# Two-layer gated cross-attention with experts on one core: the next layer's keys and values inside the fused stage's steady part, the residual on VectorE

## The chip, the cores and the metric

The kernel runs on 1 core of one Trainium2 chip. A core has five engines with a queue each: TensorE (PE; its weight loads are listed apart as PEld), VectorE (DVE), ScalarE (ACT), GpSimd (POOL) and SyncE (SP, which only starts transfers here). The metric is the device time of one execution in microseconds (us). It is measured over several runs and once with a profile, whose trace gives every instruction its start and duration.

## What is computed

`x` has 128 sequences of 64 tokens with 128 features (8192 tokens), `ctx` the same shape. Four steps follow each other, each with a residual and a gate:

```python
x = x + tanh(g_xattn[0]) * xattn0(layernorm(x), ctx)   # 16 heads of 8, softmax, output projection Wo, bias bo
x = x + tanh(g_ffn[0])   * experts(layernorm(x))       # 8 experts, the 2 best of each token, gelu
x = x + tanh(g_xattn[1]) * xattn1(layernorm(x), ctx)   # one head; keys = ctx @ Wk + bk, values = tanh(ctx @ Wv + bv)
x = x + tanh(g_ffn[1])   * quantised_ffn(layernorm(x))
```

The keys and values of `xattn1` depend on `ctx` alone, not on `x`. So they can be made at any time before the third step. All sums are in float32.

## The kernel before

Four stages run one after the other, with a barrier between them: `layer0` (the fused stage: first attention, router, splitting of the expert weights, and keys and values of the second attention), `experts`, `layer1_attention`, `layer1_ffn`. The change touches `layer0` alone.

**Tiles and steps.** The tokens are 64 tiles of 128 (two sequences each), in 16 supers of four. A Python loop over s (super) and j (0 to 3) is unrolled; t = 4s + j is the step. Every engine has a loop of its own over the same steps, and inside a step each engine's work is written out by hand, one line after another. This is the order in which its queue executes; semaphores make it wait for the others. In step t, different tiles are at different places:

- scores of tiles t and t+1 (TensorE, L545, when j is even), their mask (VectorE, L931), the largest value (L974), its subtraction (GpSimd, L333);
- transposes of tile t-2's probs (TensorE, L694, into the two banks `ps_pt`), exponentials (ScalarE, L447);
- attention of tile t-3 (L669 into `ps_o`), reciprocal and heads (VectorE, L939, L947), transpose of the heads (L704, into `turn`, a part of the bank `ps_o`), copy (ScalarE, L451);
- output of tile t-4: three products into `turn`: `x` itself by the identity (L675), a one by `bo` (L676), heads by `wo` (L677); ScalarE copies the sum back to `x_sb` (`updated_x`, L440, semaphore `y_sb`);
- tile t-5: statistics (L951) for the second layernorm; per super then `token_rows` (L460), transposes of these rows (L620), router (L629), and for each chunk of 8 tiles, in steps j=0 to 2 of an even super, the choice of two experts and each token's place (`first_choice`, `second_choice`, `places`), and one super later `gates`;
- GpSimd scatters the rows of tile t-20 to their experts: two indirect transfers a tile (L359), 16 a chunk, from t = 20 to 83. A chunk starts when its rows, places and gates are there.

For the next super TensorE transposes x and ctx at j=0, makes keys at j=1 (L565, spread by ScalarE, L369), queries and values at j=2 (L569, L574, the latter into the bank `ps_1`).

**The tail.** Steps 64 to 87 have no scores any more. The keys and values of the second attention are made there, in the 16 steps of the table `NEXT_SLOTS`. ctx is loaded a second time and transposed once more (L582, ScalarE copies it, L427), TensorE makes keys (L589) and values (L593) in the banks of the scores, ScalarE adds the keys' bias (L433), VectorE the values' bias (L990), ScalarE takes tanh (L419), SyncE stores both. SyncE also writes a padding behind each expert's rows (L176), once `ends` is there. `place_tables` (27 small instructions in a chain on VectorE) stands at t = 75 and works out which rows and which expert each of the 39 tiles of the experts stage takes; `gates` of the last chunk stands at t = 76.

```python
    NEXT_SLOTS = (65, 66, 67, 68, 69, 70, 71) + tuple(range(75, 84))
    PADS_AT, TABLES_AT = 8, 75
```

The stage ends when the last scatters and stores have landed.

## Time and profile before

| | us |
|---|---|
| median of 3 runs (1010.76 to 1012.17) | 1011.23 |
| the profiled execution | 1010.69 |
| its span (what the trace covers) | 1009.0 |
| the fused stage in it, to the first load of the experts stage | 485.4 |
| a pair of supers (317.00 to 363.55) | 46.55 |

Share of the whole span in which each engine was busy: TensorE 79%, its weight loads 62%, VectorE 72%, ScalarE 63%, GpSimd 58%. These shares mix four stages; for the change only those inside the fused stage matter, and there those of the steady part and of the tail apart. Matmuls overlap, so the cost of one on TensorE is read as the distance from its start to the start of the next, not as its duration. The granted clock is given as a share of 2.4 GHz: 0.5 is the lower level, 1.2 GHz, and a value between is a mean over both.

### The profile page before, as it was taken

The page shows a single profiled execution, that of the slowest core. Times are in us where ns is not written, and L with a number is a line of the kernel's source. Part 1 is how long each engine was busy: PE and PEld are TensorE (multiplying, and loading weights), DVE is VectorE, ACT ScalarE, POOL GpSimd, SP SyncE. Part 2 cuts the span into 40 slices and gives each one's busy share as a digit, 9 for nine tenths or more (in the row PEclk, how much of TensorE's full clock was granted, in tenths as well). Part 3 has the DMA queues.
Part 4 walks back from the last instruction along what each step waited for, and adds up shares of the span by engine and source line. Part 5 has one row for each costly group of instructions (what it writes and reads, how often), then busy time and mean ns, then how long its engine had stood idle before and what let it go on. Part 6 is the DMA issues. An engine that isn't in the chain of part 4 may idle for free. (4 is left out here: it accounts for less than half of the span.)

```text
span 1009.0 us, 20033 instructions
## 1 busy us (share of the span) xinstructions
PE 799.0 (79%) x6861; PEld 622.5 (62%) x6864; DVE 729.9 (72%) x1640; ACT 634.8 (63%) x1290; POOL 583.3 (58%) x588
## 2 busy tenths in 40 slices
PE   5389999999999998965599999999962688364155
PEld 2267777777777777754488888888741466222144
DVE  4757686767777685462388888888834899689988
ACT  5345666666666653544377777777742688499583
POOL 3144337677777768456056767766674884298500
PEclk9679999999999998887699999999985899657756
DMA  8111612212122220578466777676727733000023
GB/s 227 50 32 55 108 54 64 84 49 100 67 65 78 61 75 26 178 234 285 169 241 237 252 248 248 237 246 244 253 84 240 233 108 116 24 0 1 0 61 107
DMA packets 96532, 132.17 MB, mean 131 GB/s; under 512 B 19616, under 2 KB 70256, under 8 KB 90416
## 3 DMA queue, kind: packets, MB, share of 16 engines
q1 hardware_dynamic: 87168, 111.73, 34.2%
q0 software_dynamic: 9120, 18.91, 5.5%
q8 instruction: 56, 0.92, 0.4%
q14 instruction: 44, 0.36, 0.1%
q10 hardware_dynamic: 144, 0.26, 0.1%
HBM read 86.59 MB, written 44.18 MB: 130 GB/s over the span
## 5 line engine op out<-in xcount | busy, mean ns | idle before, releaser
L1730 POOL DMA_INDIRECT m_results<-e_y,e_to x156 | 165.2, 1059 | 95.2 <-ACT e_y L1769 57.2
L333 POOL TENSOR_TENSOR a_probs<-a_probs,a_top 128x1024 f32<-128x1024 f32 x64 | 121.8, 1903 | 128.5 <-DVE a_top L974 128.0
L359 POOL DMA_INDIRECT m_tokens_to<-r_rows,r_place x128 | 125.2, 978 | 41.3 <-issue 33.8
L1745 ACT ACTIVATE e_h<-e_ps_h,e_bias 128x512 f32<-128x512 f32 x156 | 108.4, 695 | 44.0 <-PE e_ps_h L1791 39.9
L1835 DVE TENSOR_TENSOR e_hp<-e_h,e_hp 128x512 fp32r<-128x512 f32 x156 | 111.1, 712 | 5.4
L1833 DVE CAST e_hp<-e_h 128x512 fp32r<-128x512 f32 x156 | 76.8, 492 | 41.3 <-ACT e_h L1745 37.4
L440 ACT ACTIVATE x_sb<-a_ps_o 128x128 f32<-128x128 f32 x64 | 17.7, 277 | 130.8 <-DVE a_heads L947 129.7
L939 DVE RECIPROCAL a_rsum<-a_ps_o 128x16 f32<-128x16 f32 x64 | 16.3, 255 | 97.9 <-PE a_ps_o L677 91.2
L931 DVE TENSOR_TENSOR a_probs<-a_ps_s,a_mask 128x1024 f32<-128x1024 f32 x64 | 77.9, 1217 | 9.9 <-PE a_ps_s L545 9.4
L974 DVE TENSOR_REDUCE a_top<-a_probs 128x16 f32<-128x1024 f32 x64 | 77.5, 1210 | 0.6
L1630 DVE TENSOR_REDUCE d_hpeak<-d_hid 128x1 f32<-128x2048 f32 (+1 forms) x36 | 70.6, 2039 | 9.8 <-ACT d_hid L1549 9.8
L694 PE MATMUL a_ps_pt<-ident,a_probs 128*128 128x128 f32 x512 | 75.2, 296 | 0.0
L669 PE MATMUL a_ps_o<-a_vals,a_probs_t 128*64 128x18 f32 x2048 | 72.2, 213 | 1.7 <-ACT a_heads_t L451 1.7
L669 PEld LDWEIGHTS a_ps_o<-a_vals,a_probs_t 128*64 128x64 f32 x2048 | 65.9, 139 | 12.3 <-issue 9.8
L447 ACT ACTIVATE a_probs_t<-a_ps_pt 128x512 f32<-128x512 f32 x128 | 70.4, 598 | 4.3 <-PE a_ps_pt L694 4.3
L1787 PE MATMUL e_ps_h<-e_xt,e_weights 128*128 128x512 f32 x156 | 66.2, 424 | 5.0 <-DMA e_weights<-m_weights_to 5.0
L694 PEld LDWEIGHTS a_ps_pt<-ident,a_probs 128*128 128x128 f32 x512 | 65.5, 154 | 0.4 <-POOL a_probs L333 0.4
L1791 PE MATMUL e_ps_h<-e_xt,e_weights 128*128 128x512 f32 x156 | 61.9, 397 | 0.0
L1788 PE MATMUL e_ps_h<-e_xt,e_weights 128*128 128x512 f32 x156 | 61.8, 396 | 0.0
L1800 PE MATMUL e_ps_y<-e_hp,e_weights 128*128 128x512 f32 x156 | 61.0, 391 | 0.0
L1798 PE MATMUL e_ps_y<-e_hp,e_weights 128*128 128x512 f32 x156 | 60.9, 391 | 0.0
L1799 PE MATMUL e_ps_y<-e_hp,e_weights 128*128 128x512 f32 x156 | 60.8, 390 | 0.0
(296 smaller groups left out, 2039.1 us busy)
## 6 DMA issues: line engine op xcount, KB each, us to landing
e_weights<-m_weights_to SPq DMA_DIRECT2D x39, 1024.0 KB
e_rows<-m_tokens_to SPq DMA_DIRECT2D x39, 264.0 KB, 3.8
a_ctx_in<-in_ctx_dram SPq DMA_DIRECT2D x32, 256.0 KB, 2.9
m_weights_to<-r_parts SPq DMA_DIRECT2D x8, 1024.0 KB, 4.8
c_two<-m_results SPq DMA_DIRECT2D x3, 1536.0 KB, 15.8
m_keys_t<-a_spread SPq DMA_DIRECT2D x16, 256.0 KB, 3.3
m_values<-a_probs SPq DMA_DIRECT2D x16, 256.0 KB, 4.2
c_keys_t<-m_keys_t SPq DMA_DIRECT2D x16, 256.0 KB, 2.7
```

Source lines behind the costliest of these rows:

```text
L333: pool.tensor_tensor(probs[:, j], probs[:, j], top[:, j].unsqueeze(2).broadcast_to([P, HEADS, SEQ]), ALU.subtract).then_inc(shifted, 1)
L359: pool.indirect_dma_start(tokens_to, bass.IndirectOffsetOnAxis(ap=place[:, k, q:q + 1], axis=0), rows[:, c % RING, q % CT, k, :], None).th ...
L447: act.activation(probs_t[:, j % 2, 4 * h:4 * h + 4, :], ps_pt[h][:], ACT.Exp).then_inc(pt_sb, 1)
L669: mm = pe.matmul(ps_o[SEQ * b:SEQ * b + SEQ, cols], probs_t[:, (j + 1) % 2, gr, SEQ * b:SEQ * b + SEQ], vals[(t - 3) // QUAD % 2][:, (j + ...
L694: mm = pe.transpose(ps_pt[h][:, k, :], probs[:, (j + 2) % 4, 8 * h + 2 * k:8 * h + 2 * k + 2] .rearrange("p j k -> p (j k)"), ident[:])
L931: dve.tensor_tensor(probs[:, j].rearrange("p (i k) q -> p i k q", i=BANDS), ps_s[:, :, j % 2], mask[:].unsqueeze(1).unsqueeze(1).broadcast ...
L974: dve.tensor_reduce(top[:, j], probs[:, j], AX_X, ALU.max).then_inc(top_ready, 1)
L1630: dve.tensor_reduce(hpeak[:, e, column:column + 1], h, AX_X, op).then_inc(hpeak_ready, 1)
L1730: pool.indirect_dma_start(results, bass.IndirectOffsetOnAxis(ap=to[:, v, r:r + 1], axis=0), y[:, v, r], None).then_inc(sent[v], 16)
L1745: act.activation(h[:, c], ps_h[c][:], ACT.Gelu_apprx_tanh, bias=bias[:, n % ROWS, c:c + 1]).then_inc(h_sb, 1)
L1833: dve.tensor_copy(hp[:, c, 0], h[:, c]).then_inc(h_hi, 1)
L1835: dve.tensor_tensor(hp[:, c, 1], h[:, c], hp[:, c, 0].bitcast(F32), ALU.subtract).then_inc(h_lo, 1)
```

## The change

- **Keys and values of the next layer** are made from the ctx that the steady part transposes anyway (`ctx_t`), super by super: values at j=1 (TensorE `next_values`, into the bank `ps_pt[0]`), their bias on VectorE at the head of j=2, keys at j=2 (`next_keys`, into `ps_1`), their bias on ScalarE at j=2, tanh at j=3, stores by SyncE. TensorE's values of the present layer move from j=2 to j=3 for that, VectorE's part of them behind the maximum, and one of four `token_rows` from j=2 to j=3. The second load and transposing of ctx, `NEXT_SLOTS` and all of the tail's work on keys and values are gone. They have two small buffers of their own each in place of eight borrowed ones.
- **Residual**: the product L675 goes; VectorE adds `turn` from PSUM to `x_sb`. ScalarE's `updated_x` goes.
- **Bias**: GpSimd splits `bo` once into three bf16 parts in three rows; a product of bf16 ones with these 65 rows replaces the float32 product L676.
- **Tail**: `ends` is written at t = 75, `place_tables` moves to t = 76, behind the gates of the last chunk. The eight paddings are issued after all stores, four by SyncE and four by ScalarE.

```diff
-    keys1 = spread[:].rearrange("p u k t -> p (u k) t")
-    values1 = probs[:].rearrange("p j (h k) c -> p (j h) (k c)", h=2)
+    keys1 = sb("n_keys1", [P, 2, ST], F32)
+    values1 = sb("n_values1", [P, 2, QUAD, DM], F32)
-    NEXT_SLOTS = (65, 66, 67, 68, 69, 70, 71) + tuple(range(75, 84))
-    PADS_AT, TABLES_AT = 8, 75
+    ENDS_AT, TABLES_AT = 75, 76
...
     @block.sync
...
+            if s:
+                store_keys(s - 1)
+                store_values(s - 1)
...
+        store_keys(SUPERS - 1)
         store_values(SUPERS - 1)
+        sp.wait_ge(ends_ready, 1)
+        for e in range(0, EXPERTS, 2):
+            padding_of(sp, e)
...
     @block.gpsimd
...
+        def bias_parts():
+            pool.memset(ones_row[:], 1.0).then_inc(bias_step, 1)
+            pool.memset(bias_row[:], 0.0).then_inc(bias_step, 1)
+            pool.tensor_copy(bias_hi[:], bo[0:65]).then_inc(bias_step, 1)
+            pool.wait_ge(bias_step, 3)
+            pool.tensor_tensor(bias_rest[:], bo[0:65], bias_hi[:], ALU.subtract).then_inc(bias_step, 1)
...
+                if t == 1:
+                    bias_parts()
...
     @block.scalar
...
-        def updated_x(t):
-            act.wait_ge(o_ps, t - 2)
-            act.wait_ge(o_sb, min(t - 2, TILES))
-            act.activation(x_sb[:, t - 4], turn, ACT.Copy).then_inc(y_sb, 1)
...
-                if there(t - 4, TILES):
-                    updated_x(t)
                 if there(t - 2, TILES):
                     exponentials(t, j)
                 if there(t - 3, TILES):
                     copy_heads(t)
...
+                if j == 2 and there(s, SUPERS):
+                    if s == 0:
+                        act.wait_ge(kv_in, 64)
+                    next_keys(s)
                 if j == 2 and there(m, SUPERS):
-                    token_rows(m, range(QUAD))
+                    token_rows(m, range(3))
                 if j == 3 and there(m, SUPERS):
+                    token_rows(m, (3,))
                     copy_x2(m)
+                if j == 3 and there(s, SUPERS):
+                    tanh_values(s)
...
+        act.wait_ge(ends_ready, 1)
+        for e in range(1, EXPERTS, 2):
+            padding_of(act, e)
 
     @block.tensor
...
+        def next_keys(v):
+            if v + 1 < SUPERS:
+                pe.wait_ge(k_sb, v * 4 + 8)
+            else:
+                pe.wait_ge(ct_sb, SUPERS + 1)
+            if v == 0:
+                pe.wait_ge(kv_in, 64)
+            pe.matmul(flat(ps_1), wk1[:], ctx_t[:], start=True, stop=True).then_inc(k1_ps, 1)
+
+        def next_values(v):
+            if v == 0:
+                pe.wait_ge(kv_in, 64)
+            pe.wait_ge(ct_sb, v + 2)
             for k in range(QUAD):
+                mm = pe.matmul(ps_pt[0][:, k], ctx_t[:, P * k:P * k + P], wv1[:], start=True, stop=True)
             mm.then_inc(v1_ps, 1)
...
-                    pe.matmul(turn, ident[:], x_sb[:, t - 4], start=True, stop=False)
-                    pe.matmul(turn, one[:], bo[0:1], start=False, stop=False)
+                        pe.wait_ge(bias_step, 9)
+                    pe.matmul(turn, ones_row[:], bias_row[:], start=True, stop=False)
                     mm = pe.matmul(turn, heads_t[:], wo[:], start=False, stop=True)
...
+                    if j == 2 and there(s, SUPERS):
+                        pe.wait_ge(v1_raw, s + 1)
...
+                if j == 3 and there(n, SUPERS):
+                    values(n)
...
+                if j == 1 and there(s, SUPERS):
+                    pe.wait_ge(pt_sb, exps_of(t - 2) - 1) if t >= 2 else pe.wait_ge(q_sb, 1)
+                    next_values(s)
                 if j == 2 and there(n, SUPERS):
                     pe.wait_ge(pt_sb, t * 2 - 3)
                     queries(n)
-                    values(n)
+                if j == 2 and there(s, SUPERS):
+                    next_keys(s)
...
     @block.vector
...
+        def next_values(v):
+            if v == 0:
+                dve.wait_ge(kv_in, 64)
+            dve.wait_ge(v1_ps, v + 1)
+            if v >= 2:
+                dve.wait_ge(values_out[v % 2], 16 * (v // 2))
+            dve.tensor_tensor(values1[:, v % 2], ps_pt[0][:], bv1[:].unsqueeze(1).broadcast_to([P, QUAD, DM]), ALU.add)\
+                .then_inc(v1_raw, 1)
...
+                if j == 2 and there(s, SUPERS):
+                    next_values(s)
...
+                if there(t - 4, TILES):
+                    dve.wait_ge(o_ps, t - 2)
+                    xs = x_sb[:, t - 4]
+                    dve.tensor_tensor(xs, xs, turn, ALU.add).then_inc(y_sb, 1)
...
+                if t == ENDS_AT:
+                    dve.wait_ge(placed, PLACE_OPS * NCH)
+                    dve.tensor_copy(ends[:], total[0:1, :, 0]).then_inc(ends_ready, 1)
                 if t == TABLES_AT:
                     place_tables()
```

TensorE's queue, end of step j=2 and step j=3 of an even super, before (`turn` is in `a_ps_o`, `ps_1` is a_ps, the two banks `ps_pt` are a_ps_pt):

```order
L694 MATMUL a_ps_pt<-ident,a_probs 128x128 x8
L704 MATMUL a_ps_o<-ident,a_heads 128x128
L569 MATMUL a_ps_pt<-a_xn_t,a_wq 128x512
L574 MATMUL a_ps<-a_wv,a_ctx_t 128x128 x4
L669 MATMUL a_ps_o<-a_vals,a_probs_t 64x18 x16
L675 MATMUL a_ps_o<-x_sb,ident 128x128
L676 MATMUL a_ps_o<-a_bo,a_one 128x128
L677 MATMUL a_ps_o<-a_wo,a_heads_t 128x128
L694 MATMUL a_ps_pt<-ident,a_probs 128x128 x8
L704 MATMUL a_ps_o<-ident,a_heads 128x128
L620 MATMUL a_ps_pt<-ident,r_rows 128x128 x4
```

The same place after the change:

```order
L685 MATMUL a_ps_pt<-ident,a_probs 128x128 x8
L697 MATMUL a_ps_o<-ident,a_heads 128x128
L562 MATMUL a_ps_pt<-a_xn_t,a_wq 128x512
L579 MATMUL a_ps<-a_ctx_t,n_wk 128x512
L661 MATMUL a_ps_o<-a_vals,a_probs_t 64x18 x16
L667 MATMUL a_ps_o<-a_bias_row,a_ones_row 128x128
L668 MATMUL a_ps_o<-a_wo,a_heads_t 128x128
L685 MATMUL a_ps_pt<-ident,a_probs 128x128 x8
L569 MATMUL a_ps<-a_wv,a_ctx_t 128x128 x4
L697 MATMUL a_ps_o<-ident,a_heads 128x128
L612 MATMUL a_ps_pt<-ident,r_rows 128x128 x4
```

The next layer's keys (L579) stand where the present layer's values stood, and these now stand ahead of the heads' transpose of j=3. One product of three per tile is gone, and one is bf16.

ScalarE's queue at the same place (steps j=2 and j=3), before:

```order
L440 ACTIVATE x_sb<-a_ps_o 128x128
L447 ACTIVATE a_probs_t<-a_ps_pt 128x512 x2
L451 ACTIVATE a_heads_t<-a_ps_o 128x128
L393 ACTIVATE a_q_t<-a_ps_pt,a_bq 128x512
L460 ACTIVATE r_rows<-x_sb,r_nmr,r_rstd 128x2x128 x4
L440 ACTIVATE x_sb<-a_ps_o 128x128
L447 ACTIVATE a_probs_t<-a_ps_pt 128x512 x2
L451 ACTIVATE a_heads_t<-a_ps_o 128x128
L476 ACTIVATE r_x_t<-a_ps_pt 128x512
```

After:

```order
L441 ACTIVATE a_probs_t<-a_ps_pt 128x512 x2
L445 ACTIVATE a_heads_t<-a_ps_o 128x128
L402 ACTIVATE a_q_t<-a_ps_pt,a_bq 128x512
L434 ACTIVATE n_keys<-a_ps,n_bk 128x512
L454 ACTIVATE r_rows<-x_sb,r_nmr,r_rstd 128x2x128 x3
L441 ACTIVATE a_probs_t<-a_ps_pt 128x512 x2
L445 ACTIVATE a_heads_t<-a_ps_o 128x128
L454 ACTIVATE r_rows<-x_sb,r_nmr,r_rstd 128x2x128
L470 ACTIVATE r_x_t<-a_ps_pt 128x512
```

The copies to `x_sb` are gone from the head of each step, and the fourth row (L454) stands behind the copy of the heads of j=3.

VectorE's queue from the end of j=1 to the heads of j=2, even super, after the change:

```order
L888 TENSOR_TENSOR r_parts<-r_raw,r_parts 128x2x512
L975 TENSOR_REDUCE a_top<-a_probs 128x16
L882 TENSOR_TENSOR n_values<-a_ps_pt,n_bv 128x512
L930 TENSOR_TENSOR a_probs<-a_ps_s,a_mask 128x1024
L938 RECIPROCAL a_rsum<-a_ps_o 128x16
L801 COPY r_total<-a_ps_o 128x8x8
L802 COPY r_earlier<-a_ps_o 128x64
L946 TENSOR_TENSOR a_heads<-a_ps_o,a_rsum 128x128
L951 TENSOR_TENSOR x_sb<-x_sb,a_ps_o 128x128
```

L882 (the next layer's values) and L951 (the residual) are new there; all other rows stood there before in the same order.

## Rows read from the trace of the kernel before

**Rows 1.** Timeline of the tail: start us, duration us, engine, instruction [idle before it <-what ended it].

```profile
416.22 0.71 PE L582 MATMUL a_ps_s<-ident,a_ctx_in 128*128 128x128 f32 x4
...
420.07 0.39 PE L675 MATMUL a_ps_o<-x_sb,ident 128*128 128x128 f32 x2
...
423.95 0.69 DVE L990 TENSOR_TENSOR a_probs<-a_ps_s,n_bv 128x512 f32<-128x512 f32 x1 [2.79 <-PE a_ps_s L593]
...
425.63 0.20 POOL L340 TENSOR_TENSOR r_rstd<-r_mv,r_power 128x4 f32<-128x4 f32 x1 [8.30 <-DVE r_mv L955]
...
427.22 1.04 POOL L359 DMA_INDIRECT m_tokens_to<-r_rows,r_place  x1 [0.27 <-issue]
...
454.74 0.95 POOL L359 DMA_INDIRECT m_tokens_to<-r_rows,r_place  x1 [7.53 <-DVE r_rows L842]
...
457.19 0.97 POOL L359 DMA_INDIRECT m_tokens_to<-r_rows,r_place  x1 [1.49 <-issue]
...
474.88 0.96 POOL L359 DMA_INDIRECT m_tokens_to<-r_rows,r_place  x1 [0.30 <-issue]
...
485.39 0.37 SPq L1708 DMA_DIRECT2D e_rows<-m_tokens_to  x1
```

**Rows 2.** Busy us (and instructions) in two stretches, then TensorE's mean clock, transfers.

```profile
317.00:363.55 46.55, 44.34 (x573) 34.60 (x571) 34.13 (x86) 29.02 (x64) 33.51 (x31) 0.96 0.22 71
...
400.00:410.00 10.00, 9.60 (x105) 8.51 (x105) 3.04 (x17) 2.49 (x8) 6.54 (x9) 0.83 0.08 25
```

**Rows 3.** Timeline of TensorE, steps j=2 and j=3 of an even super.

```profile
319.32 0.19 PE L635 MATMUL a_ps_o<-r_chosen,r_ones 128*128 128x64 bf16 x1
319.45 1.11 PE L669 MATMUL a_ps_o<-a_vals,a_probs_t 128*64 128x18 f32 x32
...
323.90 1.13 PE L569 MATMUL a_ps_pt<-a_xn_t,a_wq 128*128 128x512 f32 x2 [0.16 <-ACT a_probs_t L447]
324.87 1.05 PE L574 MATMUL a_ps<-a_wv,a_ctx_t 128*128 128x128 f32 x8
325.85 1.11 PE L669 MATMUL a_ps_o<-a_vals,a_probs_t 128*64 128x18 f32 x32
326.89 0.49 PE L675 MATMUL a_ps_o<-x_sb,ident 128*128 128x128 f32 x2
327.31 0.48 PE L676 MATMUL a_ps_o<-a_bo,a_one 1*128 1x128 f32 x2
327.72 0.49 PE L677 MATMUL a_ps_o<-a_wo,a_heads_t 128*128 128x128 f32 x2
...
329.26 0.33 PE L704 MATMUL a_ps_o<-ident,a_heads 128*128 128x128 f32 x1 [0.17 <-ACT x_sb L440]
329.75 0.66 PE L620 MATMUL a_ps_pt<-ident,r_rows 128*128 128x128 f32 x4 [0.16 <-ACT a_probs_t L447]
```

**Rows 4.** Timeline of VectorE, steps j=1 and j=2 of the same even super.

```profile
316.50 0.26 DVE L939 RECIPROCAL a_rsum<-a_ps_o 128x16 f32<-128x16 f32 x1 [0.33 <-PE a_ps_o L677]
...
322.35 0.24 DVE L939 RECIPROCAL a_rsum<-a_ps_o 128x16 f32<-128x16 f32 x1
```

**Rows 5.** Groups by line up to 420 us: count, busy us, mean ns, idle before.

```profile
L460 ACT ACTIVATE r_rows<-x_sb,r_nmr,r_rstd 128x256 f32<-128x256 f32 x60 | 31.0, 590 | 0.0
...
L947 DVE TENSOR_TENSOR a_heads<-a_ps_o,a_rsum 128x128 f32<-128x128 f32 x64 | 18.5, 290 | 1.5
...
L440 ACT ACTIVATE x_sb<-a_ps_o 128x128 f32<-128x128 f32 x63 | 17.5, 277 | 129.7 <-DVE a_heads L947 129.7
```

**Rows 6.** Timeline of TensorE, the same stretch of j=0 at two clock levels.

```profile
334.57 1.83 PE L694 MATMUL a_ps_pt<-ident,a_probs 128*128 128x128 f32 x8
...
338.19 1.11 PE L669 MATMUL a_ps_o<-a_vals,a_probs_t 128*64 128x18 f32 x32
...
357.94 1.04 PE L694 MATMUL a_ps_pt<-ident,a_probs 128*128 128x128 f32 x8
...
360.65 1.11 PE L669 MATMUL a_ps_o<-a_vals,a_probs_t 128*64 128x18 f32 x32
```

More of the change, by code:

```diff
@@ L44 @@
 CTX_RING = 4
-STAGED = 8
 FIRST = 3 * QUAD
@@ L75, in layer0 @@
     heads_t = sb("a_heads_t", [P, P], F32)
-    one = sb("a_one", [1, P], F32)
+    bias_hi, bias_mid, bias_row, ones_row = (sb(f"a_{n}", [65, P], BF16) for n in ("bias_hi", "bias_mid", "bias_row", "ones_row"))
+    bias_rest = sb("a_bias_rest", [65, P], F32)
     TE = [P, CT, EXPERTS]
@@ L116, in layer0 @@
     loaded = [sem(f"a_loaded{b}") for b in range(CTX_RING)]
-    keys_out, values_out = ([sem(f"n_{n}_out{u}") for u in range(STAGED)] for n in ("keys", "values"))
+    keys_out, values_out = ([sem(f"n_{n}_out{u}") for u in range(2)] for n in ("keys", "values"))
     (gates_in, q_in, k_in, w_in, ident_step, gates_ready, bq_set, own_set, stats1, step1, var_ready, std_ready,
@@ L186, in load_ctx @@
         def load_ctx(n):
+            if n > SUPERS:
+                return
             if n >= CTX_RING:
@@ L502, in _ @@
                     copy_x(n)
+                if j == 0 and there(n, SUPERS + 1):
                     copy_context(n)
@@ L710, in _ @@
                     transpose_x(n)
+                if j == 0 and there(n, SUPERS + 1):
                     transpose_context(n)
@@ L967, in _ @@
                     row_offsets(m)
-                if j == 3 and there(s + 1, SUPERS):
-                    values(s + 1)
                 if j == 1 and s % 2 == 0 and there((s - 2) // 2, EXPERTS):
@@ L974, in _ @@
                     dve.tensor_reduce(top[:, j], probs[:, j], AX_X, ALU.max).then_inc(top_ready, 1)
+                if j == 3 and there(s + 1, SUPERS):
+                    values(s + 1)
                 if s == 0 and j == 1:
```

117 lines of the change are left out of this document (28 added, 89 removed).

## Prediction, made before the changed kernel ran

> **What bounds the kernel now.** The change touches only the fused stage (layer 0), which ends where SyncE issues the first load of the experts stage, at 485.39 us [rows 1]. I read that stage in two parts: the steady part, in which all tiles are in flight (supers 2 to 15, two supers being a pair), and the tail behind the last scores.
>
> Steady part. In a pair of 46.55 us TensorE is busy 44.34 us, VectorE 34.13, GpSimd 33.51 and ScalarE 29.02 [rows 2]. TensorE is the bound, and its own order of instructions is the path: between two tiles it goes from one group to the next with waits of 0.16 and 0.17 us, both on ScalarE [rows 3]. VectorE has about 12 us of room in a pair, but not evenly. In an even super the routing chain sits in its steps j=1 and j=2: at 316.50 it waited for TensorE by only 0.33 us, at 322.35 not at all [rows 4].
>
> Tail. GpSimd is the bound. Its 16 scatters of a chunk start 1.26 us apart (0.96 and 0.30 of idle). It idles 8.30 us until the last four tiles' statistics are there (425.63), begins the seventh chunk at 427.22, and idles 7.53 us (and once 1.49) before the eighth, whose gates VectorE computes only behind place_tables [rows 1]. The last scatter starts at 474.88; 10.5 us later the next stage begins.
>
> **The change, part by part.** All sums are made against the profiled execution, 1010.69 us (span 1009.0); the median of the runs is 1011.23, so the two agree within 0.1%.
>
> *TensorE work, per pair.* L675 (0.42 us from its start to the next group's) goes for each of 8 tiles. L676 (0.41) becomes one bf16 product; the nearest row is the bf16 L635, 0.13 us to the next group. That is 0.70 x 8 = 5.6 us less. Added are next_keys, as long as L569 (0.97), and next_values, as long as L574 (0.98), once in each super: 3.9 us more [rows 3]. Net -1.7 us per pair. (The transposes and copies of the context that the tail made a second time are gone, but the tail pays for none of them, as below.)
>
> *Waits relieved.* ScalarE no longer stands in front of its exponentials waiting for VectorE's heads, and the residual on VectorE follows the heads at once, without a hop to ScalarE. The 0.17 and 0.16 us before L704 and L620 are of this kind; 0.33 x 5 steps = 1.6 us per pair. Bounds: 0, if VectorE is late, and 3.1, twice as much, since the weight loads wait too. I take -1.6.
>
> *The residual itself* costs VectorE about what L947 does there, 0.29 us a tile, against ScalarE's 0.28 in L440 [rows 5]. The Trainium skill ("VectorE: DVE Perf Modes", section Specifications) says that ScalarE sits closer to PSUM and VectorE closer to SBUF, which speaks against this move. By that rule I would charge VectorE more than ScalarE; by the two rows the whole difference over 64 tiles is 0.8 us, and none of it is on TensorE's path. The sum goes by the rows.
>
> *A new wait at j=3, per super.* The fourth token_rows moves from j=2 to j=3, behind copy_heads. TensorE's transposes of the rows (L620 before, L612 now) wait for it. From the start of the transpose of the heads that is its own 0.33, the copy (as L440, 0.28) and one row (L460, 0.59), with two handovers 1.2 to 1.3 us; TensorE fills 0.2 of it, and 0.16 was waited for before. So +0.85 a super, +1.7 a pair. Bounds: 0, if ScalarE gets there sooner than I see, and 2.4, if the exponentials push it back.
>
> *VectorE in even supers.* next_values (0.69 as in L990, [rows 1]) now stands ahead of the mask of j=2, and two residuals of 0.29 lie between 316.50 and the heads of j=2: 1.27 us more in a place with 0.33 or no slack. The hop to ScalarE that goes gives 0.37 back. Queued behind it are TensorE's transposes of probs at j=2 (they wait for v1_raw, since next_values reads their bank) and the transpose of the heads. I take +0.9 a pair; bounds 0 and 1.6. In odd supers nothing is late: VectorE has its 1.5 us waits there.
>
> *Sum of the steady part.* -1.7 - 1.6 + 1.7 + 0.9 = -0.7 us a pair, times 6.5 pairs = -4.6 us. (In the last super GpSimd sets the pace; nothing changes there.) Bounds a pair -4.8 and +2.3, so -31 and +15.
>
> *Clock.* At 334.57 to 338.19 the stretch from L694 to the second L669 ran at the lower level and took 3.62 us; the same stretch at the full level took 2.71 (357.94 to 360.65) [rows 6]. So one fall costs 0.9 us. The pair's mean clock is 0.96, about one fall. Before it TensorE had done scores, router and attention, products of few columns, without a wait. The change puts a wait of about 1 us right ahead of that same stretch, so I expect more falls: one in every fourth super more, +3 us, bounds 0 and one in each super, +13.
>
> *Start.* next_values(0), next_keys(0) and bias_parts stand where VectorE works on the statistics of 52 tiles; 0.7 us of VectorE comes after it. +1 us, bounds 0 and 3. Keys and values are stored by SyncE between context loads that run four supers ahead: nothing, unless a store is waited for. The two copies on ScalarE (512 columns each, about L990's 0.69) replace four L440 of 0.28 in a super: nothing, ScalarE has 17 us of room a pair.
>
> *Tail.* (a) The keys and values of the next layer leave it. From 416.22 to 420.07 TensorE worked on them in front of the last tile's product, 3.85 us, and VectorE stood 2.79 us for them at 423.95 with the last tile's statistics behind it; together 6.6 us, and with the shorter product of the last four tiles (4 x 0.7 = 2.8) 9.4. GpSimd's idle time there is 8.30 us, and no more than that can go: the seventh chunk starts 8.3 us sooner. Bounds 4 and 9.3. (b) place_tables comes behind the last gates. From those statistics to the gates I estimate 11 us (four L460 of 0.59, 2.2 for transposes and router, some 25 small VectorE instructions at a quarter of a microsecond); the seventh chunk takes 16 x 1.26 = 20 us, so the gates are there in time and both waits before the eighth go: 7.53 + 1.49 - 2 x 0.30 = 8.4 us. Bounds 5 and 8.4. (c) The paddings on two queues start when the places are known, some 25 us before the last scatter, and take no part: 0. Tail -16.7 us, bounds -9 and -17.7.
>
> **Sum**: -4.6 + 3 + 1 - 16.7 = -17.3 us; 1010.7 - 17.3 = 993.4, say 993 us.
>
> **Rivals.**
> R1, the new waits are hidden. If ScalarE is early at j=3 and VectorE keeps pace, the steady part gives -3.3 x 6.5 = -21 us and the clock stays: 1010.7 - 21 + 1 - 16.7 = 974 us. For it: ScalarE and VectorE have 12 to 17 us of room a pair. Against: the two places are exactly where they are late.
> R2, the clock falls once more in every super: +13 in place of +3, 1003 us. For it: the mean clock is 0.83 in 400 to 410 us, where TensorE waits more [rows 2]. The Trainium skill ("TensorE: Matmul & The Clock Gate", section "HAM oscillation") says the same of waits between bursts, that the engine falls back to its half clock and must warm up anew; [rows 6] agree on the price of a fall, but there it fell with no wait ahead.
> R3, slower. TensorE stands at its lower level for half of the steady part (seven pairs, 330 us), because each super now has a wait of a microsecond ahead of its few-column products and one at j=2. In such time a quarter is lost (0.9 of 3.62): 330 x 0.5 x 0.25 = 41 us, 7 of them there before. 1010.7 - 20.3 (the sum without its clock term) + 34 = 1024 us. It turns slower from a mean clock of about 0.82 on.
> R4, no change to be measured: tail and steady part cancel, 1009 to 1013.
>
> **How the numbers follow.** Forecast 0.58 (983 to 1000), R1 0.19, R2 0.14, R3 0.06, R4 0.03. The range of 8 in 10 holds the forecast's, most of R2's and the upper half of R1's: 974 to 1004. A measurement of this kernel tells about 0.2% (2 us) from no change. Faster: the first three, 0.91; within: 0.03; slower: 0.06.
>
> **What would show it.** After the change the page of the tail should show the scatters in two unbroken chunks of 16 with no idle over 1 us between them, and the first load of the experts stage 17 us nearer to the last scores. The steady part: a pair of about 46 us; TensorE waiting for ScalarE's r_rows before L612 about 0.9 us in each super; the wait before L697 at j=2 of even supers longer than 0.73 us; L882 on VectorE with its 0.69 us. Wrong is the forecast if pairs take under 44.5 us (R1), if the mean clock is under 0.9 (R2, R3), or if GpSimd still waits before the eighth chunk.

## The result, and the profile after

| | before | after |
|---|---|---|
| median | 1009.99 us (10 runs, 1007.50 to 1014.31) | 972.37 us (9 runs, 970.02 to 977.11) |
| the profiled execution | 1010.69 | 970.71 |
| its span | 1009.0 | 969.0 |
| to the first load of the experts stage | 485.39 | 445.99 |

The change makes the kernel faster, ratio 0.963 (95% interval 0.961 to 0.965): 38 us, where 17 were forecast. Of the 40.0 us between the two profiled executions, 39.4 lie in the fused stage. Its pieces, read from the starts of GpSimd's subtraction of tile t (L333 before, L340 after) and of its scatters:

| stretch | before | after | difference | forecast |
|---|---|---|---|---|
| start to tile 0 | 22.29 | 21.00 | -1.3 | +1 for both |
| tile 0 to tile 8 | 58.65 | 51.74 | -6.9 | |
| tile 8 to tile 63 | 317.97 | 301.86 | -16.1 | -4.6 and +3 |
| tile 63 to the seventh chunk | 28.31 | 23.57 | -4.7 | -8.3 |
| seventh chunk to the last scatter | 47.66 | 39.24 | -8.4 | -8.4 |
| last scatter to the next stage | 10.51 | 8.58 | -1.9 | 0 |

Not every difference of a microsecond is the change's: over the 18 profiles of this document tile 0 came between 20.8 and 23.0 us, in no order that follows the kernels, and the stages behind the fused one, whose code no run touches, took 523 to 532 us. So the -1.3 of the first row is within that spread, and a few us of a total are better read from the stretches.

The timeline of GpSimd at tiles 0, 8 and 63, before and after:

```profile
22.29 1.90 POOL L333 TENSOR_TENSOR a_probs<-a_probs,a_top 128x1024 f32<-128x1024 f32 x1 [0.71 <-DVE a_top L974]
...
80.94 1.90 POOL L333 TENSOR_TENSOR a_probs<-a_probs,a_top 128x1024 f32<-128x1024 f32 x1 [1.16 <-DVE a_top L974]
...
398.91 1.91 POOL L333 TENSOR_TENSOR a_probs<-a_probs,a_top 128x1024 f32<-128x1024 f32 x1
```

```profile
21.00 1.90 POOL L340 TENSOR_TENSOR a_probs<-a_probs,a_top 128x1024 f32<-128x1024 f32 x1 [0.84 <-DVE a_top L975]
...
72.74 1.90 POOL L340 TENSOR_TENSOR a_probs<-a_probs,a_top 128x1024 f32<-128x1024 f32 x1 [3.04 <-DVE a_top L975]
...
374.60 1.91 POOL L340 TENSOR_TENSOR a_probs<-a_probs,a_top 128x1024 f32<-128x1024 f32 x1
```

**Steady part.** Four pairs each (tile 24 to tile 56): 46.8 us before, 44.4 after. The windows view, two pairs of before and two of after (columns as in [rows 2]):

```profile
221.91:269.48 47.57, 45.32 (x602) 35.47 (x602) 34.19 (x86) 30.59 (x69) 33.25 (x29) 0.96 0.20 69
269.48:315.12 45.64, 43.10 (x574) 33.13 (x570) 34.24 (x86) 29.52 (x67) 33.55 (x29) 1.00 0.21 71
```

```profile
160.09:204.57 44.48, 41.15 (x568) 31.79 (x567) 36.42 (x96) 30.84 (x62) 33.43 (x29) 0.96 0.29 98
204.57:248.92 44.35, 41.02 (x568) 31.81 (x567) 36.42 (x96) 30.83 (x62) 33.42 (x29) 0.96 0.28 97
```

Over the four pairs TensorE's busy time falls from 178.3 to 164.3 us, 3.5 a pair; its waits grow from 8.9 to 13.5, 1.1 a pair; the mean clock is 0.96 in both. Where work and waits are is seen in TensorE's timeline of j=1 to j=3 of an even super, after:

```profile
297.44 1.11 PE L661 MATMUL a_ps_o<-a_vals,a_probs_t 128*64 128x18 f32 x32
298.49 0.23 PE L667 MATMUL a_ps_o<-a_bias_row,a_ones_row 65*128 65x128 bf16 x1
298.56 0.44 PE L668 MATMUL a_ps_o<-a_wo,a_heads_t 128*128 128x128 f32 x2
299.97 1.90 PE L685 MATMUL a_ps_pt<-ident,a_probs 128*128 128x128 f32 x8 [0.97 <-DVE n_values L882]
...
305.60 0.23 PE L667 MATMUL a_ps_o<-a_bias_row,a_ones_row 65*128 65x128 bf16 x1
305.67 0.44 PE L668 MATMUL a_ps_o<-a_wo,a_heads_t 128*128 128x128 f32 x2
305.94 1.04 PE L685 MATMUL a_ps_pt<-ident,a_probs 128*128 128x128 f32 x8
...
308.88 0.63 PE L612 MATMUL a_ps_pt<-ident,r_rows 128*128 128x128 f32 x4 [0.90 <-issue]
```

The row of before that belongs to it:

```profile
328.05 1.04 PE L694 MATMUL a_ps_pt<-ident,a_probs 128*128 128x128 f32 x8
```

The output products take 0.34 us from L667 to L685 (305.60 to 305.94), against 1.16 from L675 to L694 before (from 326.89, [rows 3], to 328.05). The two new waits are there: the rows at j=3, 0.90 in nearly every super, and the next layer's values at j=2 of even supers, 0.97, behind which L685 takes 1.90 in place of 1.04 because the clock fell. It fell at such a wait once in each of the four pairs.

**Tail**, the timeline after, where [rows 1] answer:

```profile
390.71 0.29 DVE L951 TENSOR_TENSOR x_sb<-x_sb,a_ps_o 128x128 f32<-128x128 f32 x1 [0.35 <-PE a_ps_o L668]
...
395.69 0.19 DVE L867 COPY r_logits<-a_ps_o 128x32 f32<-128x32 f32 x1 [4.49 <-PE a_ps_o L621]
395.80 0.28 DVE L954 BATCH_NORM_STATS2 stats<-x_sb 128x6 f32<-128x128 f32 x1
...
396.58 0.20 POOL L347 TENSOR_TENSOR r_rstd<-r_mv,r_power 128x4 f32<-128x4 f32 x1 [5.71 <-DVE r_mv L958]
...
398.17 1.04 POOL L368 DMA_INDIRECT m_tokens_to<-r_rows,r_place  x1 [0.27 <-issue]
...
437.41 0.95 POOL L368 DMA_INDIRECT m_tokens_to<-r_rows,r_place  x1 [0.30 <-issue]
445.99 0.37 SPq L1704 DMA_DIRECT2D e_rows<-m_tokens_to  x1
```

All 32 scatters of the last two chunks follow each other with 0.30 or 0.31 us between them. But GpSimd still idles 5.71 us before the seventh chunk: the last tile's residual is written at 391.0, and its statistics stand on VectorE behind the copy of another super's logits, which waits 4.49 us for the router. The windows show why that router is late: TensorE is at its lower level for the whole tail. The first row is of before, from tile 63 to the seventh chunk; the others are of after, the same stretch and two windows there:

```profile
398.91:427.22 28.31, 26.13 (x229) 21.40 (x227) 11.56 (x51) 14.09 (x32) 14.68 (x16) 0.87 0.45 148
```

```profile
374.60:398.17 23.57, 16.05 (x143) 13.78 (x142) 10.30 (x52) 5.81 (x14) 14.63 (x16) 0.51 0.28 100
...
380.00:390.00 10.00, 7.73 (x82) 6.63 (x80) 5.50 (x24) 2.07 (x6) 7.68 (x10) 0.50 0.37 142
390.00:400.00 10.00, 3.61 (x15) 2.88 (x14) 2.44 (x15) 4.20 (x9) 3.64 (x5) 0.50 0.24 79
```

### The profile page after: what moved, and what is told of

It reads as the page before. It is cut to its first block and busy times, and to the rows that moved or that the text cites. A ratio compares the mean times of both kernels' runs of the same rounds, so it can differ in the third digit from the quotient of the medians.

```text
span 969.0 us, 19452 instructions
## 1 busy us (share of the span) xinstructions
PE 729.4 (75%) x6609; PEld 567.1 (59%) x6612; DVE 735.2 (76%) x1704; ACT 616.0 (64%) x1211; POOL 591.1 (61%) x596
## 5 line engine op out<-in xcount | busy, mean ns | idle before, releaser
L340 POOL TENSOR_TENSOR a_probs<-a_probs,a_top 128x1024 f32<-128x1024 f32 x64 | 122.0, 1906 | 98.8 <-DVE a_top L975 98.1
L368 POOL DMA_INDIRECT m_tokens_to<-r_rows,r_place x128 | 128.4, 1003 | 33.0 <-issue 32.7
L1829 DVE CAST e_hp<-e_h 128x512 fp32r<-128x512 f32 x156 | 74.7, 479 | 43.1 <-ACT e_h L1741 39.7
L685 PE MATMUL a_ps_pt<-ident,a_probs 128*128 128x128 f32 x512 | 72.5, 289 | 7.8 <-DVE n_values L882 7.8
L685 PEld LDWEIGHTS a_ps_pt<-ident,a_probs 128*128 128x128 f32 x512 | 62.5, 149 | 9.7 <-issue 9.7
L1757 ACT ACTIVATE e_xt<-e_ps_x 128x512 fp32r<-128x512 f32 x39 | 23.3, 598 | 56.1 <-PE e_ps_x L1810 56.1
L1810 PE MATMUL e_ps_x<-ident,e_rows 128*128 128x128 f32 x156 | 24.3, 280 | 40.5 <-DMA e_rows<-m_tokens_to 40.5
```

The source lines that it names most:

```text
L340: pool.tensor_tensor(probs[:, j], probs[:, j], top[:, j].unsqueeze(2).broadcast_to([P, HEADS, SEQ]), ALU.subtract).then_inc(shifted, 1)
L368: pool.indirect_dma_start(tokens_to, bass.IndirectOffsetOnAxis(ap=place[:, k, q:q + 1], axis=0), rows[:, c % RING, q % CT, k, :], None).th ...
L685: mm = pe.transpose(ps_pt[h][:, k, :], probs[:, (j + 2) % 4, 8 * h + 2 * k:8 * h + 2 * k + 2] .rearrange("p j k -> p (j k)"), ident[:])
L1829: dve.tensor_copy(hp[:, c, 0], h[:, c]).then_inc(h_hi, 1)
```

## The experiments

The runs were made in four batches, each on one chip with its own runs of the kernel before (medians 1010.4 to 1011.2 us), and each ratio is against those. The first two groups below are a batch each, the first three kernels of "Sums of parts" and the first of the last group are the third, and the other four are the fourth. "Pair" is the mean of tiles 24 to 56, "first eight" is tile 0 to tile 8.

### The parts of the change, each alone

```diff
-                    pe.matmul(turn, ident[:], x_sb[:, t - 4], start=True, stop=False)
-                    pe.matmul(turn, one[:], bo[0:1], start=False, stop=False)
+                    pe.matmul(turn, one[:], bo[0:1], start=True, stop=False)
...
-                    updated_x(t)
...
+                    dve.tensor_tensor(xs, xs, turn, ALU.add).then_inc(y_sb, 1)
```

> The kernel before with one part of the change: the product of x by the identity goes, VectorE adds the projection from PSUM to x_sb, ScalarE's copy back to x_sb goes; bias still a float32 product, keys and values of the next layer still in the tail. Theory W (TensorE's own work sets the steady part): the product's 0.42 us goes for each of 64 tiles and so do the two waits of 0.16 us behind ScalarE's copy, so a pair falls from 46.5 to about 41.6 us and the time by about 38 us, to 972. Rival V (a wait takes the work's place): VectorE, with 2.3 us more a pair, is late in the even supers, a pair stays above 44.5 us and the time above 993.

The next kernel adds `bias_parts` and the bf16 product:

```diff
-                    pe.matmul(turn, one[:], bo[0:1], start=True, stop=False)
+                    pe.matmul(turn, ones_row[:], bias_row[:], start=True, stop=False)
```

> The kernel before with the residual on VectorE and the bias as one bf16 product; keys and values of the next layer still in the tail. Theory W: the output products take 0.34 us a tile in place of 1.16, 0.82 x 64 = 52 us of TensorE's work, and the waits for ScalarE's copy go; a pair of about 38.5 us, time about 947, and this kernel beats the whole change by some 25 us. Rival V: VectorE's 36 us of work a pair and the handovers between engines become the bound, a pair of 42 us or more, time 970 or more, no better than the whole change.

The third is the changed kernel with both undone:

```diff
-                    pe.matmul(turn, ones_row[:], bias_row[:], start=True, stop=False)
+                    pe.matmul(turn, ident[:], x_sb[:, t - 4], start=True, stop=False)
+                    pe.matmul(turn, one[:], bo[0:1], start=False, stop=False)
...
-                    dve.tensor_tensor(xs, xs, turn, ALU.add).then_inc(y_sb, 1)
...
+                    updated_x(t)
```

> The changed kernel with the residual and the bias as before (product of x by the identity, float32 bias product, ScalarE's copy back): what is left of the change is the next layer's keys and values in the steady part, the reordered rows and values, the tables behind the gates and the paddings on two queues. Theory W: TensorE gets 3.3 us more work and about 2.9 us more waits a pair (rows at j=3, next values at j=2), so a pair of 52 to 53 us; steady part +45 us, tail -13 to -17: time about 1040. Rival H (the added work sits in time that TensorE waited anyway): a pair of 48 us or less and, with the tail, 1005 or less.

```diff
-    PADS_AT, TABLES_AT = 8, 75
+    PADS_AT, ENDS_AT, TABLES_AT = 8, 75, 76
...
+                if t == ENDS_AT:
+                    dve.tensor_copy(ends[:], total[0:1, :, 0]).then_inc(ends_ready, 1)
```

> The kernel before, with place_tables moved behind the gates of the last chunk and nothing else. Theory G (GpSimd's scatters end the stage): both waits before the eighth chunk go, 8.4 us, time about 1001.5. Rival K (the next layer's keys and values and their stores end the stage, the last one is issued at 475.2, as late as the last scatter): the chunk starts sooner but the stage gains less than 4 us, 1006 or more.

| | time | ratio (95%) | pair | first eight |
|---|---|---|---|---|
| before | 1011.2 | | 46.8 | 58.7 |
| residual | 976.5 | 0.963 (0.955 to 0.970) | 41.4 | 57.1 |
| residual and bias | 955.7 | 0.944 (0.938 to 0.949) | 39.7 | 54.4 |
| next layer fused, with the rest | 1025.3 | 1.012 (1.007 to 1.018) | 50.3 | 55.0 |
| tables late | 1002.8 | 0.990 (0.984 to 0.996) | 46.8 | 58.7 |

Theory W has the direction of all three and the size of the first. The second is short of it (955.7 for 947), and so is the third (1025.3 for 1040, a pair of 50.3 for 52 to 53). Two pairs of the kernel with residual and bias:

```profile
233.79:273.70 39.91, 36.11 (x548) 28.42 (x547) 36.16 (x94) 28.57 (x58) 34.57 (x29) 1.00 0.25 82
273.70:313.60 39.90, 36.12 (x548) 28.43 (x547) 36.15 (x94) 27.82 (x56) 34.65 (x30) 1.00 0.24 82
```

A window tells a pair only if it holds the instructions of just one. That of the kernel with the next layer fused from 177.00 to 227.41 us holds a group of attention products too many (622 instructions of TensorE). Cut at TensorE's own scores, a pair of that kernel, and one of the changed kernel with the rows moved (below), at the full clock both:

```profile
320.62:370.14 49.52, 46.13 (x593) 35.47 (x592) 35.32 (x88) 32.06 (x70) 33.52 (x30) 1.00 0.23 77
```

```profile
191.54:233.09 41.55, 39.29 (x567) 30.72 (x566) 36.34 (x96) 30.60 (x63) 33.42 (x29) 1.00 0.30 104
```

At the full clock TensorE is busy 43.1 us a pair before (269.48 to 315.12), 36.1 without the old products (-7.0), 46.1 with the next layer's work (+3.0), and 39.3 with both (-3.8, the addition now +3.2). The added products themselves take 0.95 and 0.99 us a super, 3.9 a pair, but others take less where they stand beside them; why is not isolated. So the two parts pull against each other: the whole gain of the steady part is the products', and making the keys and values there costs more than it gives back. In the kernel with residual and bias TensorE waits 3.8 us in these pairs (39.9 - 36.1), where the 2.2 of before less the forecast 1.6 would be 0.6: VectorE is busy 36.2 of 39.9, as much as TensorE, and the heads' transposes wait for its residual. So the pair stayed at 39.7, above the 38.5 expected. The tables' move gives 8.5 us alone (G): its scatters, too, run in one piece.

These kernels also tell what emptying the tail is worth. From tile 63 to the seventh chunk it takes 28.3 us before, 18.4 with residual and bias alone, where the keys and values are still made in the tail, and 32.8 with the next layer fused and the old products, where they are gone. The windows of the latter two:

```profile
348.83:367.20 18.37, 17.17 (x168) 13.75 (x167) 13.21 (x54) 12.21 (x26) 15.18 (x16) 1.00 0.63 208
```

```profile
418.13:450.90 32.77, 24.29 (x165) 20.04 (x165) 9.46 (x48) 8.18 (x21) 15.14 (x16) 0.52 0.20 72
```

The start of the seventh chunk came 9.9 us sooner by the shorter output products, at a clock of 1.00, and 4.5 us later without the keys and values, at 0.52.

### The waits and the cold tail of the changed kernel

```diff
-                    token_rows(m, range(3))
+                    token_rows(m, range(QUAD))
                 if j == 3 and there(m, SUPERS):
-                    token_rows(m, (3,))
```

> The changed kernel with all four token_rows back at j=2 (nothing at j=3). Theory R (the new wait at j=3 is the rows' place, as predicted): TensorE's wait of 0.90 and 1.08 us before the transposes of the rows goes in each super, a pair falls from 44.4 to about 42.5 us, time about 958. Rival X: the fourth row pushes the exponentials of j=3 back by 0.5 us and TensorE waits for these instead, a pair of 43.9 or more, 968 or more.

959.85 us, 0.949 (0.946 to 0.953); pair 42.0. R holds: the wait before the rows' transposes is gone and with it most falls of the clock, though the wait for the next layer's values (0.98) is still there. Two pairs of it, the second with a fall, which costs 1.7 us:

```profile
198.91:240.47 41.56, 39.30 (x568) 30.72 (x567) 36.35 (x96) 30.61 (x62) 33.43 (x28) 1.00 0.30 104
240.47:283.72 43.25, 40.96 (x568) 31.24 (x567) 36.70 (x96) 30.61 (x62) 34.58 (x29) 0.96 0.29 99
```

```diff
-                if j == 1 and s % 2 == 0 and there((s - 2) // 2, EXPERTS):
-                    low_parts((s - 2) // 2)
...
                     values(s + 1)
+                if j == (3 if s < SUPERS else 1) and s % 2 == 0 and there((s - 2) // 2, EXPERTS):
+                    low_parts((s - 2) // 2)
```

> The changed kernel with low_parts (1.2 us of VectorE, once a pair) moved from j=1 to j=3 of the even supers, behind the values. Theory Q (VectorE comes late to the next layer's values at j=2 of even supers, and the clock falls because TensorE waits there 1.1 us): wait and fall go, a pair of about 42.5 us, time about 958. Rival C (the fall has another cause and stays, at this place or another): only the wait goes, a pair of 43.4, time about 965. Rival Z: VectorE is late in j=0 of the odd super instead, 970 or more.

967.01 us, 0.956 (0.952 to 0.959); pair 43.4. The wait of 0.97 goes and the clock is 1.00 in all four pairs, as Q says; but VectorE is late at j=0 of the odd super instead, as Z says. The pair and the time are those that C gave, by chance, since C let the fall stay. TensorE's timeline there:

```profile
308.68 0.33 PE L697 MATMUL a_ps_o<-ident,a_heads 128*128 128x128 f32 x1 [0.99 <-DVE x_sb L951]
```

The next kernel adds `pe.matmul(flat(ps_1), wk1[:], ctx_t[:], start=True, stop=True)`, read by nobody, in ten places of steps 63 to 67 (not nine, as the expectation counts):

> The changed kernel with a float32 product of 512 columns, whose result nobody reads, in nine places of TensorE's steps 63 to 68. Theory H (the tail gained less than forecast because TensorE, with the keys and values gone, stands at 0.50 of its clock from 376 us on): the clock stays up, attention, transposes and router take their full-clock durations, and the seventh chunk starts 3 to 5 us sooner behind the last scores; time about 968. Rival D (the chain is VectorE's and the handovers'): the start moves by less than 1 us, or comes later, 971 to 975.

968.36 us, 0.959 (0.955 to 0.962); tile 63 to the seventh chunk 19.5 us in place of 23.6. H holds. It is no sooner than the 19.3 of a kernel that still makes the keys and values there (residual, bias and tables, below). Windows:

```profile
376.00:380.00 4.00, 4.00 (x50) 2.69 (x46) 2.42 (x14) 1.36 (x3) 3.44 (x5) 1.00 0.11 35
380.00:390.00 10.00, 9.40 (x86) 5.61 (x83) 6.47 (x27) 3.96 (x10) 7.69 (x10) 1.00 0.49 180
```

```diff
-                if j == 0 and there(s - 3, SUPERS):
+                if j == 0 and there(s - 3, SUPERS) and s != SUPERS + 1:
                     take_logits(s - 3)
...
                     gates(c)
+                if j == 0 and s == SUPERS + 1:
+                    take_logits(s - 3)
```

> The changed kernel with the copy of super 14's logits moved behind the last tile's statistics and the gates in step 68 on VectorE. Theory L (the seventh chunk waits for the last statistics, and these wait on VectorE behind the logits, from 391.2 to 395.7): the chunk starts 4.5 us sooner behind the last scores, the eighth follows at once or waits under 1 us; time about 967.5. Rival M: the eighth chunk's gates come no sooner than now, so the wait moves between the chunks and the time stays at 972.

969.72 us, 0.959 (0.956 to 0.963); tile 63 to the seventh chunk 18.9 us, 4.7 less, and the scatters stay in one piece. L holds in the place; the median gained 2.7, less than the stretch, and in the profiles the later stages took 2.3 us more.

### Sums of parts

Residual, bias and tables of the first group together:

```diff
-                    pe.matmul(turn, ident[:], x_sb[:, t - 4], start=True, stop=False)
-                    pe.matmul(turn, one[:], bo[0:1], start=False, stop=False)
+                    pe.matmul(turn, ones_row[:], bias_row[:], start=True, stop=False)
...
+                if t == TABLES_AT:
+                    place_tables()
```

> The kernel before with the residual on VectorE, the bf16 bias and place_tables behind the gates; keys and values of the next layer in the tail. Theory A (the parts add up: 955.7 of the kernel without the tables' move, 8.5 us for the move as measured alone): 947 us, 25 us under the whole change. Rival B (with the steady part 54 us shorter, the keys and values made in the tail end the stage and not the scatters): the last scatter comes 8 us sooner and the stage ends less than 3 us sooner, 953 or more.

947.32 us, 0.940 (0.935 to 0.945). A: the parts add up, to within an interval of 5 us either way (that they do so to 0.3 us is chance). This kernel is 25 us under the whole change.

With the diffs of `low_parts` and `take_logits` on top:

> The kernel of the run before this one with low_parts moved from j=1 to j=3 of even supers and super 14's logits copied behind the statistics and gates in step 68. Theory A: TensorE's waits of 0.59 and 1.56 us for VectorE at j=2 of even supers shrink by about 1.2 us a pair, 8 us in all, and the seventh chunk starts up to 2 us sooner: 937 to 940. Rival B: VectorE (36.2 of 39.9 us busy in a pair) has no room left anywhere, and the wait moves to the odd super: 945 or more.

946.07 us, 0.935 (0.929 to 0.941), not told apart from the one before; pair 39.9. Rival B: VectorE has no free place. In the profile the last two chunks came 3.5 us later than without the two moves; why stays open.

The changed kernel with the four diffs above (rows, `low_parts`, unread products, `take_logits`):

> The changed kernel with four moves at once: all rows at j=2, low_parts at j=3, logits of super 14 behind the gates, TensorE kept busy in steps 63 to 68. Theory A (they add up: -12.5, -5.4, -4.0 and -2.6 from 972.4): 948 us. Rival B (rows and low_parts relieve the same place, and in the tail the eighth chunk's gates set the end): 955 or more. Against the run before this one it tells what it costs to make the next layer's keys and values in the steady part rather than in the tail: by TensorE's 4.0 us a pair it should be the slower one by 5 to 15 us.

963.75 us, 0.956 (0.951 to 0.960), slower than the rows' move alone; pair 44.4. B's range holds it, but not for B's reason, and it is 17.7 us slower than the run before it, where 5 to 15 were expected. VectorE's lateness at j=0 has grown, since TensorE comes there sooner, and behind it the clock falls in three pairs of four:

```profile
261.31 0.33 PE L704 MATMUL a_ps_o<-ident,a_heads 128*128 128x128 f32 x1 [2.08 <-DVE x_sb L962]
...
264.85 1.92 PE L690 MATMUL a_ps_pt<-ident,a_probs 128*128 128x128 f32 x8
```

```profile
199.27:241.54 42.27, 39.06 (x568) 30.63 (x567) 37.90 (x96) 30.75 (x62) 34.28 (x28) 1.00 0.31 101
241.54:286.84 45.30, 42.41 (x568) 33.37 (x567) 38.54 (x96) 30.86 (x62) 34.44 (x29) 0.92 0.28 95
```

The fall costs 3 us of a pair here. The same three moves without that of `low_parts`:

> The changed kernel with three moves: all rows at j=2, logits of super 14 behind the gates, TensorE kept busy in steps 63 to 68; low_parts stays at j=1. Theory S (low_parts at j=3 makes VectorE late at j=0 of the next super, TensorE waits 2 us there and its clock falls, in each pair): pairs of 41.6 us with few falls, clock in them 1.00, time about 954, 10 us under the kernel with low_parts moved too. Rival T (the tail's two moves hurt each other): pairs as said, but the seventh chunk no sooner than with one of them alone, 958 or more.

955.04 us, 0.943 (0.937 to 0.949); pair 42.0. S holds. In the tail the two moves gave 5.7 us from tile 63 to the last scatter, not the 8.8 of their sum: GpSimd had idled 5.71 there, and now it comes to the seventh chunk straight from the sixth.

This is the best kernel here with the next layer's work in the steady part. Against that with residual, bias and tables it is 7.7 us slower by the medians, though the two intervals (0.937 to 0.949, 0.935 to 0.945) overlap; in the profiles the pair is 42.0 against 39.7, and tile 0 to the first load 405 us against 394.

### The first supers, and the stage's end

The kernel before with `values(s + 1)` behind the maximum:

```diff
-                if j == 3 and there(s + 1, SUPERS):
-                    values(s + 1)
...
                     dve.tensor_reduce(top[:, j], probs[:, j], AX_X, ALU.max).then_inc(top_ready, 1)
+                if j == 3 and there(s + 1, SUPERS):
+                    values(s + 1)
```

> The kernel before with VectorE's values(s + 1) moved behind the largest value at j=3, nothing else. Theory E (part of what the change gained in the first supers is this order): GpSimd gets tile 3's largest value about 1.8 us sooner and the first eight tiles take 2 us less; the steady part, bound by TensorE, is as before: 1009 us. Rival F: the order gives nothing in the first supers either (the clock does all of it), 1011.

1006.75 us, 0.997 (0.995 to 1.000), first eight 53.2 us: E, and in that stretch more than its size (5.5 for 2). The whole time is 3.8 us less, which its interval does not tell from no change. The opposite edit in the changed kernel:

> The changed kernel with VectorE's values(s + 1) back ahead of the largest value at j=3. Theory E (the order keeps TensorE's clock up in the first supers): TensorE waits over 2 us at 53 to 54 us, stands at about 0.75 of its clock for the next 10 us, and the first eight tiles take 55 to 57 us in place of 51.7; time 976. Rival F (inside the change the next layer's products keep TensorE busy there anyway): 52 to 53 us, time within 1 us of 972.

981.8 us, 0.970 (0.964 to 0.977), first eight 58.3 us, 6.5 more. E again, against the rival. TensorE's wait for tile 0's heads transpose and the window behind it, in four kernels; before:

```profile
53.80 0.33 PE L704 MATMUL a_ps_o<-ident,a_heads 128*128 128x128 f32 x1 [2.47 <-ACT x_sb L440]
...
50.00:60.00 10.00, 7.37 (x60) 6.13 (x60) 5.67 (x8) 4.33 (x9) 3.92 (x7) 0.74 0.25 78
60.00:70.00 10.00, 9.67 (x94) 6.45 (x93) 5.11 (x10) 6.14 (x15) 6.23 (x6) 0.75 0.01 3
```

The kernel before with the order alone:

```profile
53.73 0.33 PE L704 MATMUL a_ps_o<-ident,a_heads 128*128 128x128 f32 x1 [1.05 <-ACT x_sb L440]
...
50.00:60.00 10.00, 8.79 (x105) 6.82 (x109) 7.26 (x14) 5.84 (x16) 3.84 (x8) 1.00 0.26 81
```

The changed kernel, and the same with the order undone:

```profile
51.53 0.33 PE L697 MATMUL a_ps_o<-ident,a_heads 128*128 128x128 f32 x1 [1.07 <-DVE x_sb L951]
...
50.00:60.00 10.00, 8.49 (x134) 6.59 (x131) 7.32 (x13) 8.40 (x18) 5.96 (x8) 1.00 0.26 83
```

```profile
54.13 0.47 PE L697 MATMUL a_ps_o<-ident,a_heads 128*128 128x128 f32 x1 [3.63 <-DVE x_sb L951]
...
50.00:60.00 10.00, 6.37 (x56) 5.76 (x55) 7.27 (x15) 4.42 (x9) 4.29 (x7) 0.70 0.22 71
```

In the two kernels with waits of 2.47 and 3.63 us the clock is down in the window behind it; in the two with 1.05 and 1.07 it holds. The wait is short when the maximum of tile 3 does not queue behind 1.8 us of values.

That order in the kernel with residual, bias and tables:

> The kernel with the residual on VectorE, the bf16 bias and the tables' move, keys and values of the next layer in the tail, and now values(s + 1) behind the largest value too. Theory E: TensorE's wait of 3.09 us at 54 us falls to about 1.5 us, its clock holds, the first eight tiles take 50 us in place of 53 to 54; time 943. Rival F: the wait is VectorE's residual now and stays, 947.

944.55 us, 0.934 (0.927 to 0.941), the lowest median of all, though its interval overlaps that of the kernel without the order, so a gain over it is not shown. First eight 49.8 us as E says, 3.2 less; but the pair grew from 39.7 to 40.7, with the clock at 0.96 in three pairs of four, and from tile 8 to tile 63 it takes 3.9 us more, which takes back all of it. In each of these three a wait of 1.56 us, which has no fall behind it in the kernel with residual and bias, is followed by one:

```profile
197.16 0.47 PE L716 MATMUL a_ps_o<-ident,a_heads 128*128 128x128 f32 x1 [1.56 <-DVE x_sb L962]
197.43 1.92 PE L582 MATMUL a_ps_pt<-a_xn_t,a_wq 128*128 128x512 f32 x2
```

The changed kernel's paddings on one queue:

```diff
-        for e in range(0, EXPERTS, 2):
+        for e in range(EXPERTS):
             padding_of(sp, e)
...
-        for e in range(1, EXPERTS, 2):
-            padding_of(act, e)
```

> The changed kernel with all eight paddings on SyncE's queue. Theory P (what the stage's end gained, 10.5 to 8.6 us from the last scatter to the first load, comes from stores that are no longer under way then): nothing changes, 972, first load 8.6 us behind the last scatter. Rival O (the second queue does it): the first load comes 10 us or more behind the last scatter, 974.

973.47 us, 0.960 (0.954 to 0.967), first load 8.6 us behind the last scatter: P, the second queue is worth nothing. In all ten profiles with keys and values in the steady part this distance is 8.58 to 8.72 us, in the eight with them in the tail 10.2 to 11.5. So the 1.9 us come with their absence from the tail; that it is their stores which are still under way then is a reading, which no run isolates.

## Why the prediction was wrong, step by step

The direction was right and both new waits were found in the places named, but the gain was more than twice the forecast. The steps that failed are TensorE's work in the steady part, which makes two thirds of the miss, and the start. In the tail, part (a) has a fitting number but the wrong cause.

- **TensorE work, "net -1.7 us per pair"**: the term that failed. At the full clock it is -3.8 (43.1 to 39.3; -3.5 between the two kernels with their falls in it). The removal was mis-sized, -5.6 against -7.0 for residual and bias: the three output products went from 1.16 to 0.34 us a tile, since the bf16 product costs 0.07 us, not 0.13, and L668 0.27 where L677 took 0.33, which the sum left as it was. That makes -6.6; the rest is in other groups, above all the transposes of the heads (2.4 to 1.9 us a pair). The addition, forecast at +3.9, takes that much by its own distances, but TensorE's busy time grew by only 3.0 to 3.2, since neighbours take less. In all 2.1 us a pair, over the 6.9 pairs from tile 8 to tile 63 about 14 us of the miss of 21.
- **Waits, "-1.6 + 1.7 + 0.9" = +1.0**: the sum measured +1.1. The row wait, forecast to grow by 0.85 a super, grew by 0.74, from 0.16 to 0.90; undoing it gave 12.5 us, falls included. The wait for v1_raw is 0.97, before L685; the wait before L697 at j=2, which was to grow over 0.73, is gone. The relieved waits are gone as said.
- **Clock, "+3 us"**: about +2, an estimate. The mean clock is 0.96 in both, but of TensorE's busy time in a pair 1.5 us are owed to the falls before (44.6 against 43.1 at the full clock) and 1.8 after (41.1 against 39.3). The new waits bring a fall in each pair, in place of those that were there before and not in addition to them. Without the row wait most falls went, and without the other one all of them did.
- **Start, "+1 us"**: missed. The first eight tiles take 6.9 us less (the 1.3 us before them are within the spread). The step counted only what was added. That the values moved behind the maximum was named in the account of the change and given no price; it shortens the wait at 54 us and keeps the clock, and alone it is worth 5.5 us of this stretch in the kernel before and 6.5 in the changed one. Residual and bias alone give 4.2 there, so the two do not add up, and their share within the whole is open.
- **Tail (a), "8.3 us sooner"**: 4.7, inside its bounds, but by luck. The step said that the keys and values hold the seventh chunk back. Residual and bias alone, with the keys and values still in the tail, brought it 9.9 us sooner; the next layer fused, with them gone, made it 4.5 us later. The work that left had kept TensorE's clock up: 0.51 in this stretch, where it was 0.87. Filling the gaps gave back 4.1 us. The Trainium skill ("TensorE: Matmul & The Clock Gate", section "HAM oscillation") describes an engine that falls back in its waits between bursts and starts the next one cold. In direction the trace of this tail agrees, as the clock was 0.50 with the gaps and 1.00 with them filled; the prediction used that rule for the steady part only.
- **Tail (b), 8.4**: 8.4, and 8.5 for this move alone. **(c), 0**: right for the second queue; the 1.9 us less from the last scatter to the next stage were overlooked.
- **The residual on VectorE, 0.29 us**: L951 takes 0.27 to 0.29, as L440 did on ScalarE. The Trainium skill ("VectorE: DVE Perf Modes", section Specifications) places ScalarE closer to PSUM; no price of that shows in these rows.
- **R1** (both new waits hidden, 974 us) gives nearly the measured time, and the pair of 44.4 is under the 44.5 that was to be its sign, but both waits are there: it has the number by chance.

And one thing the sum hid: it set the keys' and values' +3.9 a pair against the tail's -16.7 without asking what each part is worth alone. Of the tail's gain 8.4 us are the tables'. The 4.7 are what the 9.9 of residual and bias leave beside the 4.5 that the keys' and values' leaving costs there, and only the 1.9 us at the stage's end come with that leaving. As it was built, with the fourth row at j=3 and a cold tail, moving them into the steady part cost 972.4 - 947.3 = 25 us net. Some 17 of these are the row's place, the tail's clock and the place of super 14's logits, which the kernel with three moves mends (955.0). About 8 are left, 11 by the profiles.

## What to carry to other kernels

Price each part of a change alone, against the bound of the place it goes to: work that fills a bound engine's steady part to empty a tail in which it was hidden is a loss, even if the whole comes out faster. Price every reordering too, above all in the first steps, where here one wait more or less decided on the clock of the stretch behind it. And before an engine's last work in a tail is taken away, ask what kept its clock up.

## What the runs showed of the hardware

Falls of TensorE's clock follow waits, but by no single length, and some come without one: in the kernel before it fell in four pairs of five between 119 and 354 us, where no wait of TensorE is over 0.8 us. Waits of 2.08, 2.47 and 3.63 us each had one behind it; 1.84, in the kernel with the 2.08, had none. 1.56 had none with residual and bias alone, and one in each of three pairs when VectorE's values stood behind the maximum too. 0.97 had one in each pair when a wait of 0.90 stood in every super, and in one pair of four when these were gone; 1.05 had none. What TensorE did in the supers between was not varied, so what else decides stays open. A fall costs 0.9 to 3 us in the steady part, and filling a tail's gaps with unread products kept 1.00 where 0.50 stood.
